# Spreading the experts' combine weights by transfers instead of selection matmuls

### Which function is being tuned?

```python
weights, idx = _gate(xf, gate_w, gate_b)                 # two experts of 16 for each token
combine = (one_hot(idx, E) * weights[..., None]).sum(1)  # (tokens, 16)
h1 = einsum('td,edi->tei', xf, We1) + be1
h3 = einsum('td,edi->tei', xf, We3) + be3
h = silu(h1) * h3
yo = einsum('tei,eid->ted', h, We2) + be2
y = einsum('te,ted->td', combine, yo)
z = (silu(xf @ ws1 + bs1) * (xf @ ws3 + bs3)) @ ws2 + bs2
x = x + layernorm(y + z)
```

### What was edited?

The selection constant and its matmuls are taken out. The weights of a batch are transposed with a third, unsplit copy of the 16 columns, and ScalarE moves these 16 rows to a tile `c_rows`. SyncE then issues eight transfers for each batch; each reads two rows of `c_rows` and writes each to 64 partitions of a tile `c_spread`, of which there are eight, in the former operand tile `km`. VectorE's second multiply reads `c_spread` from SBUF and waits for its transfer. The transfers for a batch are issued as the units of the batch before are done. For batch 0 they are issued ahead of `turn_o` for the last batch, and for that batch's weights the transposes and the evacuation are moved ahead of the first expert unit.

```diff
-        sel = sb("sel", [P, (NP - 1) * P], F32R)
+        c_rows = sb("c_rows", [P, 2, T])
...
+        c_spread = [kmf[:, 8 + i, :].bitcast(F32) for i in range(NP - 1)]
-        comb = sb("comb", [P, NT, 2 * E])
+        comb = sb("comb", [P, NT, 3 * E])
...
-            sp.dma_start(cst[:, SEL:TRI], const[:, SEL:TRI]).then_inc(w_in, 16)
...
+            def spread_c(b):
+
+                sp.wait_ge(cT_ready, b + 1)
+                for p in range(1, NP):
+                    if b:
+                        sp.wait_ge(h_done, (b - 1) * NP + p + 1)
+                    two = slice(2 * E + 2 * (p - 1), 2 * E + 2 * p)
+                    sp.dma_start(c_spread[p - 1], c_rows[two, b % 2, :].unsqueeze(1).broadcast_to([2, INTER, T])
+                                 ).then_inc(c_in[p - 1], 16)
+
+            sp.wait_ge(st_ready, B * G * NV)
+            spread_c(0)
             turn_o(LAST)
             save_xf(B - 2, use_number(LAST, "xfT"))
-            load_xf(2, 0)
-            save_xf(LAST, use_number(B, "xfT"))
-            sp.wait_ge(xf_saved, 32 * B + 1)
-
-            with sp.Fori(0, B // 2 - 2) as i:
-                store_out(i * 2)
-                load_xf(i * 2 + 3, 1)
-                store_out(i * 2 + 1)
-                load_xf(i * 2 + 4, 0)
-            store_out(B - 4)
-            load_xf(B - 1, 1)
-            for b in range(B - 3, B):
-                store_out(b)
+            for b in range(B - 1):
+                if b == 2:
+                    save_xf(LAST, use_number(B, "xfT"))
+                    sp.wait_ge(xf_saved, 32 * B + 1)
+                spread_c(b + 1)
+                if b:
+                    store_out(b - 1)
+                if b + 2 < B:
+                    load_xf(b + 2, b % 2)
+            store_out(B - 2)
+            store_out(LAST)
...
-                if p >= 1:
-                    if p == 1:
-                        pe.wait_ge(cT_ready, b + 1)
-                    if not early:
-                        pe.wait_ge(h_done, q - 1)
-                    last = nc.tensor.matmul(ps_c[par][:, :], sel[:, P * (p - 1):P * p], cT[b_parity(b, par, p)],
-                                            start=True, stop=True)
                 last.then_inc(h3_ready, 1)
...
                 for t in range(NT):
-                    last = nc.tensor.transpose(ps_m[0:2 * E, P * t:P * t + P], comb[:, t, :], ident)
+                    last = nc.tensor.transpose(ps_m[0:3 * E, P * t:P * t + P], comb[:, t, :], ident)
...
-                        claim_misc(last_misc_before_c(0) + 1)
-                        c_transposes(0)
...
             pe.wait_ge(weights_lo, 5)
+            claim_misc(last_misc_before_c(0) + 1)
+            c_transposes(0)
             for b in range(B):
                 expert_batch(b, b % 2)
...
-                nc.scalar.activation(cT[parity][0:2 * E, :], ps_m[0:2 * E, :], ACT.Identity).then_inc(cT_ready, 1)
+                nc.scalar.activation(cT[parity][0:2 * E, :], ps_m[0:2 * E, :], ACT.Identity)
+                nc.scalar.activation(c_rows[2 * E:3 * E, parity, :], ps_m[2 * E:3 * E, :], ACT.Identity
+                                     ).then_inc(cT_ready, 1)
...
-            act.wait_ge(pv_done, B * G * NT)
             act.wait_ge(st_ready, B * G * NV)
-            evacuate_o(LAST, G - 1)
             act.wait_ge(cT_cleared, 1)
             evacuate_c(0, 0)
+            act.wait_ge(pv_done, B * G * NT)
+            evacuate_o(LAST, G - 1)
...
                 nc.vector.tensor_copy(comb[:, :, 0:E].bitcast(F32R), c).then_inc(comb_hi, 1)
+                nc.vector.tensor_copy(comb[:, :, 2 * E:3 * E], c)
...
-                nc.vector.tensor_tensor(hbuf[p % 3], ps_c[par][:, :], gated[p % 3], ALU.mult).then_inc(h_done, 1)
+                dve.wait_ge(c_in[p - 1], 16 * b + 16)
+                nc.vector.tensor_tensor(hbuf[p % 3], c_spread[p - 1], gated[p % 3], ALU.mult).then_inc(h_done, 1)
```

More of the change, by code:

```diff
@@ L102, in use_number @@
     return b * len(USES) + (after_first - len(USES) + USES.index(name))
-IDENT, MASK, SEL, TRI, REV = 0, P, 2 * P, 2 * P + (NP - 1) * P, 2 * P + (NP - 1) * P + EG * EG
+IDENT, MASK, TRI, REV = 0, P, 2 * P, 2 * P + EG * EG
 ONES = REV + E
@@ L133, in shape_constants @@
     c[:, MASK:MASK + P] = np.where(allowed, 0.0, MASKED)
[L134 to L137, removed]
     c[:, TRI:TRI + EG * EG] = (np.arange(EG)[None, :] < np.arange(EG)[:, None]).astype(np.float32).reshape(1, -1)
@@ L282, in block_kernel @@
         xf_in = [sem("xf_in0"), sem("xf_in1")]
+        c_in = [sem(f"c_in{p}") for p in range(1, NP)]
         wait_carrier = [sem("wait_carrier_dve"), sem("wait_carrier_pool"), sem("wait_carrier_sp")]
@@ L342, in _ @@
             sp.dma_start(wa[:, :, :], w_attn).then_inc(wattn_in, 16)
-            sp.dma_start(cst[:, IDENT:SEL], const[:, IDENT:SEL]).then_inc(ident_in, 16)
+            sp.dma_start(cst[:, IDENT:TRI], const[:, IDENT:TRI]).then_inc(ident_in, 16)
             sp.dma_start(cst[:, TRI:], const[:, TRI:]).then_inc(const_in, 16)
@@ L719, in down @@
                 if p == 1:
+                    pe.wait_ge(cT_ready, b + 1)
                     c = cT[b_parity(b, par, p)]
@@ L857, in split_experts @@
                 if part == 0:
-                    act.wait_ge(w_in, 48)
+                    act.wait_ge(w_in, 32)
                     act.wait_ge(be_cleared, 2)
@@ L861, in split_experts @@
                         nc.scalar.activation(dst, src, ACT.Identity).then_inc(weights_hi, 1)
-                    nc.scalar.activation(sel[:, :], cst[:, SEL:TRI], ACT.Identity).then_inc(weights_hi, 1)
                 dst, _, src = third(part)
@@ L1488, in split_experts @@
             def split_experts(part):
-                pool.wait_ge(weights_hi, 4 + part)
+                pool.wait_ge(weights_hi, 3 + part)
                 carry_wait()
```

### Where does the old version spend its time?

One profiled execution on the slowest core, in us unless ns is written; L12 is line 12 of the kernel. 1 busy time (PEld: TensorE's weight loads), 2 busy tenths in 40 slices (PEclk: granted clock), 3 DMA queues, 4 the chain that ended last, 5 costly groups with the idle time before them and its releaser, 6 DMA issues. The chain is left out here.

```text
span 614.3 us, 11959 instructions
## 1 busy us (share of the span) xinstructions
PE 564.9 (92%) x3466; PEld 367.1 (60%) x3466; DVE 440.2 (72%) x870; ACT 360.1 (59%) x642; POOL 320.5 (52%) x461
## 2 busy tenths in 40 slices
PE   3789999999999999999999998887999999999993
PEld 2355555655555555555555554535888877888881
DVE  4676667867966976876877778854687769876763
ACT  3366676656666666667567565455456565555451
POOL 6863434643544534534643543273477646656753
PEclk9599999989999999999999999888999999999996
DMA  6522323232332322332322324102101111011001
GB/s 222 142 60 58 77 58 80 71 82 66 78 94 61 85 81 73 85 83 72 85 54 93 84 65 144 37 35 90 35 1 41 58 40 53 0 52 52 19 0 34
DMA packets 30623, 41.48 MB, mean 68 GB/s; under 512 B 7520, under 2 KB 12928, under 8 KB 30464
## 3 DMA queue, kind: packets, MB, share of 16 engines
q1 hardware_dynamic: 30472, 40.96, 24.8%
q10 hardware_dynamic: 120, 0.15, 0.2%
HBM read 13.56 MB, written 14.94 MB: 46 GB/s over the span
## 5 line engine op out<-in xcount | busy, mean ns | idle before, releaser
L842 ACT ACTIVATE pt<-ps_b 128x512 f32<-128x512 f32 (+1 forms) x352 | 190.9, 559 | 121.8 <-PE ps_b L562 117.2
L1044 DVE TENSOR_REDUCE negmax<-ps_a 128x2 f32<-128x1024 f32 (+2 forms) x192 | 196.9, 1041 | 57.8 <-PE ps_a L532 55.0
L562 PE MATMUL ps_b<-qd,km 104*128 104x256 f32 (+3 forms) x512 | 152.6, 359 | 9.2 <-ACT pt L842 5.1
L562 PEld LDWEIGHTS ps_b<-qd,km 104*128 104x128 f32 x512 | 83.8, 191 | 87.8 <-ACT pt L842 44.1
L1521 POOL TENSOR_TENSOR km<-pt,km 128x512 fp32r<-128x512 f32 x72 | 93.1, 1293 | 71.7 <-ACT km L945 70.1
L532 PE MATMUL ps_a<-km,qd 96*128 96x512 f32 (+1 forms) x352 | 129.6, 443 | 0.4 <-DMA km<-qk_split 0.4
L1393 POOL TENSOR_SCALAR_AFFINE_SELECT pt<-pt 64x512 f32<-64x512 f32 x128 | 85.5, 668 | 67.1 <-ACT pt L842 47.2
L578 PE MATMUL ps_o<-pt,vaug 128*32 128x512 f32 (+3 forms) x1024 | 96.4, 451 | 0.5 <-POOL pt L1398 0.5
L938 ACT ACTIVATE pt<-ps_a,b13c 128x512 f32<-128x512 f32 x72 | 49.4, 687 | 69.4 <-PE ps_a L490 69.3
L1288 DVE SCALAR_TENSOR_TENSOR pt<-ps_a,b13c,pt 128x512 f32<-128x512 f32 x64 | 47.7, 746 | 39.9 <-PE ps_b L705 25.2
L526 PE MATMUL ps_a<-mask_bf,ident_bf 128*128 128x128 bf16 (+2 forms) x352 | 63.4, 256 | 13.3 <-DVE negmax L1044 9.4
(11 more groups left out here) (143 smaller groups left out, 740.2 us busy)
## 6 DMA issues: line engine op xcount, KB each, us to landing
o_kept<-o_raw SPq DMA_DIRECT2D x32, 256.0 KB, 2.0
qd<-qk_split SPq DMA_DIRECT2D x32, 128.0 KB
km<-qk_split SPq DMA_DIRECT2D x125, 32.0 KB
qd<-qk_split SPq DMA_DIRECT2D x32, 64.0 KB
oT_in<-o_kept SPq DMA_DIRECT2D x8, 256.0 KB, 3.4
after<-inv_kept SPq DMA_DIRECT2D x8, 256.0 KB, 3.2
xfT_kept<-xfs_hi SPq DMA_DIRECT2D x8, 256.0 KB, 2.1
xfT_kept<-xfs_lo SPq DMA_DIRECT2D x8, 256.0 KB, 2.2
```

The lines of the kernel that those rows point to most:

```text
L562: last = nc.tensor.matmul(bank[:, i * width:i * width + width], km[0:ROWS_SHIFTED, g, j, P * k:P * k + P], qd[0:ROWS_SHIFTED, g, 0:width], ...
L842: nc.scalar.activation(pt[:, k, heads[0]:heads[0] + len(heads), T - width:T], src, ACT.Exp).then_inc(exps_done, 1)
L1044: nc.vector.tensor_reduce(negmax[:, g % 2, t, heads[0]:heads[0] + len(heads)], src, AX.X, ALU.max, negate=True).then_inc(maxes_done, 1)
```

### How long did it take before?

| | before |
|---|---|
| measured time, median of 3 (lowest to highest) | 618.99 us (618.64 to 619.26) |
| profiled execution, own time / span | 616.39 us / 614.3 us |
| busy, share of the span: TensorE / VectorE / ScalarE / GpSimd | 92% / 72% / 59% / 52% |
| TensorE busy in 440 to 480 us, granted clock | 40.0 of 40 us, 1.00 |
| VectorE busy in 500 to 540 us | 35.05 of 40 us |
| main transfer queue | 30472 packets, 40.96 MB, 24.8% of 16 DMA engines' span |

### What was predicted before the run?

The spread transfers on two DMA engines become the limit instead of TensorE: 418 us before the first, 64 x 5.8 = 371, then 16, 8, 15 and 5 give 833, say 830 us, between 765 and 940.

### Did it help?

Slower: a run takes 79.7% more time than it did.

The changed kernel took 1111.37 us (median of 3 runs, 1110.35 to 1115.07) against 618.99 us. The ratio is 1.797, with a 95% interval of 1.790 to 1.804: slower, as forecast, but by far more than forecast, and outside the range.

The account below looks back on a forecast made before the run.

Parts of the forecast that it names:

- Two engines: Expert stage's weight spreads: each transfer reads two rows of one tile, so it uses two DMA engines.
- 24 GB/s for each engine: Weight spreads: each engine moves 24 GB/s, from 382 GB/s over 16 full engines, so two need 5.5 us for 256 KB.
- 5.8 us a transfer: Weight spreads: estimated time of each 256 KB transfer on two engines; eight make 46 us a batch against TensorE's 20.
- The sum: Whole kernel: 418 us until the first spread, 371 for 64 spreads, then 16, 8, 15 and 5, making 833, say 830.
- The stores, the loads and the wait of the last attention output: Expert stage: other loads and stores on the same engines about 16 us, last attention output behind the first eight spreads 8.
- The other side: Expert stage: transfers spread over all 16 engines, about 1 us each, landing a batch ahead; 611 us; faster had chance 0.06.
- only the second multiply's source changes: VectorE in the expert stage: nothing but the source of the second multiply changes; no time was counted for it.
- 15 us of TensorE time freed: Expert stage: taking out 64 selection matmuls of 0.23 us each frees at most 15 us of TensorE time.
- 7 us lost at the start: Expert stage, in the 611 us case: some 7 us come back while the last attention output waits.

### Why the direction was right and the size wrong

The forecast was 830 us, between 765 and 940; the kernel took 1111 us against 619. The main cause of the 1111 us: the combine weights come by 64 transfers of 256 KB, and each takes 10.6 us (25 GB/s), so that a batch of eight needs about 85 us, where a batch of the kernel before took 23 us (its 64 selection matmuls start within 181 us). There are two limits to a transfer, and each has its own run. The lower one sets the 10.6 us: the two neighbouring SBUF rows that are read give 25 GB/s together. Behind it stands the one that the prediction had: two DMA engines, which give 50 GB/s.

- **Two engines: right.** The prediction read from the key copies that a transfer's engines are limited by the rows of its source, and took two. The trace shows two small closing packets for each spread, one for each engine that took part, and 16 for each once a transfer reads a single row into 64 partitions. The Trainium skill, page "DMA: Bandwidth & Descriptors", section "Why a DMA increments its semaphore by 16 and not by 1", takes the largest number up to 16 that divides the slowest dimension other than 1 of both patterns. The packets agree in both forms. With this limit alone (two engines, rows from DRAM or rows 64 partitions apart) the kernel took 804 and 801 us.
- **24 GB/s for each engine: wrong, and this is the step that failed.** The prediction took the rate from a stretch in which 16 engines were full, and made 5.8 us a transfer of it. That price is right where the source lets it be: 5.70 us from DRAM and 5.67 us from rows 64 partitions apart, both on two engines. But the two rows of a pair lie side by side in SBUF, and read together they gave 25 GB/s, so 10.6 us. It isn't the number of engines (16 of them, on one of these rows at a time, moved 27 GB/s, and the kernel took 1007 us), not the same bytes read again (other bytes of two neighbouring rows: 1111 us), and not the writing side (DRAM to the same 128 partitions moved 50 GB/s). The Trainium skill, page "SBUF — State Buffer", section "Door 1: The DMA port swizzle", has groups of four neighbouring partitions, each with the four that lie 32 above it, on one DMA port, with about 27 GB/s, and partitions 64 apart on different ports. The 25 GB/s beside each other and 50 GB/s at a distance of 64 agree with that. Other distances were not run. Groups of four fit the trace of the run with 16 engines: it read 16 neighbouring rows one after the other, at 27 GB/s, and rose for a moment to 84, 58 and 64 GB/s after about every four rows. A hint, and no more, stood in the trace of the kernel before: the key copies, whose eight rows lie side by side, took 24.2% of 16 engines' time in 64.4 to 66.0 us for 45 packets, so 0.14 us each though 16 of them were tiny, where the full stretch had 0.09 us (101.2% in 67.0 to 67.6 us, 112 packets). They also write to few partitions, so it isn't certain that their source slowed them.
- **The sum, with the one term put right:** the spreads then take 64 x 10.6 = 678 us instead of 371; with 418 us ahead of the first, 15 behind the last and 5 from span to time it is 1116 us, against 1111 measured. The stores, the loads and the wait of the last attention output, 24 us in the prediction's sum, lie inside these 10.6 us, which are the mean distance of two multiplies.
- **The other side, 611 us if all 16 engines took part: wrong twice.** All engines on the rows in SBUF gave 1007 us. With the rows in DRAM as well it was 640 us, and a cost that the prediction had left out showed: it said that on VectorE only the second multiply's source changes. That source was PSUM and became SBUF, and the multiply went from 692 to 1161 ns on average while GpSimd's subtraction read SBUF beside it. With the first product in PSUM it was back at 687 ns and the time at 624 us. Two SBUF operands alone don't make it long: in the changed kernel the same multiply took 0.69 us where GpSimd did nothing, and 1.58 us beside a subtraction. The Trainium skill, page "SBUF — State Buffer", section "Who interferes with whom", says that a VectorE instruction with two SBUF inputs contends with a GpSimd instruction that reads SBUF. The trace agrees, with a multiply that ended 0.55 us after the subtraction beside which it began.
- **15 us of TensorE time freed, 7 us lost at the start:** the 64 matmuls are gone, but no run turned that into a gain. In the best variant, 624 us, TensorE was busy 9 us less in 420 to 440 us, at the start of the expert stage, which is near the 7 us of the forecast. In 440 to 600 us it was busy 6.7 us less, with waits for ScalarE and VectorE (3.9 and 3.5 us) that the kernel before hardly had (1.3 us). Together that is about what was freed. The time is still 7 us above that of the kernel before on the same chip. In the traced run the attention stage's last store was issued 3 us later than in the profile before (419.75 against 416.62 us); where the rest of the 7 us comes from stays open.

The runs in one table, by what each run changed:

| kernel | engines | source of the rows | second multiply reads | us |
|---|---|---|---|---|
| before | none | selection matmul | PSUM and SBUF | 619 |
| changed | 2 | neighbouring SBUF rows | two from SBUF | 1111 |
| one row a transfer | 16 | neighbouring SBUF rows | two from SBUF | 1007 |
| other bytes of neighbouring rows | 2 | neighbouring SBUF rows | two from SBUF | 1111 (one run) |
| two rows, 64 partitions apart | 2 | SBUF | two from SBUF | 801 (one run) |
| 128 rows from DRAM, two engines | 2 | DRAM | two from SBUF | 804 (one run) |
| one row a transfer from DRAM | 16 | DRAM | two from SBUF | 640 |
| the same, first product in PSUM | 16 | DRAM | SBUF and PSUM | 624 |

The runs with rows 64 apart, from DRAM on two engines and with other bytes multiply by wrong weights; the amount of work is the same.

### What carries over to other kernels?

Price a transfer that fans a few SBUF rows out to many partitions from its narrowest place, and count two of them: the engines (closing packets in a trace tell how many) and the rows that are read; the rate for each engine, taken from a transfer over many partitions, held here for two engines (24 forecast, 25 GB/s measured), but not for two neighbouring rows. Before a matmul into PSUM is replaced by a copy into SBUF, look at who reads it: a VectorE operation that gets a second SBUF operand can wait for GpSimd. And a matmul of 0.23 us on the engine that is the limit can still be cheaper than 256 KB of traffic.

### What was not expected of the hardware?

- Two neighbouring SBUF rows read by transfers gave 25 GB/s to two engines, and one such row at a time 27 GB/s to 16; two rows 64 partitions apart gave 50 GB/s to two.
- With two such transfers outstanding, the issue of the third held SyncE for 6.33 us, where that of the first took 0.60 us. What stands behind it in SyncE's order waits as well: the transfer of the last attention output's sums, issued at 419.33 us before, was issued at 477.64 us.
- A multiply of two SBUF operands took up to 1.83 us beside GpSimd, against 0.69 us with one of them in PSUM. It goes the other way too: where the multiply began first (520.44 us in the changed kernel, 0.69 us), the subtraction that began 0.04 us later took 1.81 us instead of 1.29.
